# A feature-interaction tower: GpSimd's order, the place of the transposes, the order of two loads, and a second buffer of squares

**Trace summary.** The page is one execution under the profiler, slowest core; times in us unless marked ns, Lnnn a source line. Parts: engine busy times, 40 slices in busy tenths (PEclk is TensorE's granted clock), DMA queues, the critical chain, the costliest instruction groups (busy, mean ns, idle before and its releaser), DMA issues. The chain is left out here.

```text
span 1409.8 us, 14000 instructions
## 1 busy us (share of the span) xinstructions
PE 1208.0 (86%) x5048; PEld 384.3 (27%) x5048; DVE 1115.7 (79%) x533; ACT 843.5 (60%) x883; POOL 915.4 (65%) x582
## 2 busy tenths in 40 slices
PE   0796969988988989988898989988897988889998
PEld 0222222322222222322222222322222222222343
DVE  0185969989797979989798979989797979989820
ACT  0266737576665747576675747676574748676432
POOL 7756885858586786858587685858587685724300
PEclk9798989999998999999999999999998999999999
DMA  2504353442524353442534353442435353442100
GB/s 45 193 28 139 112 172 136 159 150 84 187 102 131 124 171 138 153 156 81 169 105 149 124 170 138 143 167 73 157 104 167 126 169 140 131 175 93 43 6 1
DMA packets 85554, 176.65 MB, mean 125 GB/s; under 512 B 17800, under 2 KB 64648, under 8 KB 69340
## 3 DMA queue, kind: packets, MB, share of 16 engines
q1 hardware_dynamic: 69100, 171.52, 33.3%
q0 software_dynamic: 16384, 4.23, 4.0%
HBM read 156.28 MB, written 19.41 MB: 125 GB/s over the span
## 5 line engine op out<-in xcount | busy, mean ns | idle before, releaser
L493 PE MATMUL acc<-slot,w_sb 128*64 128x512 f32 x3840 | 909.3, 622 | 31.2 <-DVE slot L403 30.5
L341 POOL DMA_INDIRECT emb<-in_tbl,ids_sb x512 | 484.4, 946 | 152.3 <-issue 147.5
L493 PEld LDWEIGHTS acc<-slot,w_sb 128*64 128x64 f32 x3840 | 272.6, 143 | 656.5 <-issue 473.6
L403 DVE TENSOR_TENSOR slot<-x_ps,rep_b 128x2048 f32<-128x2048 f32 x128 | 286.9, 2283 | 32.6 <-PE acc L493 32.6
L362 POOL TENSOR_TENSOR pool_prod<-s_sb,rep_a 128x2048 f32<-128x2048 f32 x32 | 145.7, 4554 | 246.1 <-issue 179.2
L403 DVE TENSOR_TENSOR slot<-x_ps,rep_a 128x2048 f32<-128x2048 f32 x128 | 287.0, 2285 | 19.7 <-ACT x_ps L674 18.4
L362 POOL TENSOR_TENSOR pool_prod<-s_sb,rep_b 128x4096 f32<-128x4096 f32 x32 | 286.1, 8940 | 16.5 <-ACT s_sb L665 16.5
L665 ACT ACTIVATE s_sb<-x_sb 32x1024 f32<-32x1024 f32 x256 | 270.0, 1055 | 4.2
L403 DVE TENSOR_TENSOR slot<-s_ps,rep_a 128x2048 f32<-128x2048 f32 x98 | 221.1, 2284 | 62.6 <-ACT rep_a L618 56.4
L403 DVE TENSOR_TENSOR slot<-tr,rep_a 128x2048 f32<-128x2048 f32 x62 | 139.0, 2285 | 113.6 <-issue 78.2
L493 PE MATMUL acc<-pool_prod,w_sb 128*64 128x512 f32 x768 | 177.4, 597 | 2.3 <-POOL pool_prod L362 2.3
(11 more groups left out here) (60 smaller groups left out, 259.7 us busy)
## 6 DMA issues: line engine op xcount, KB each, us to landing
rep_b<-rows_dram SPq DMA_DIRECT2D x64, 1024.0 KB, 6.7
rep_a<-rows_dram SPq DMA_DIRECT2D x62, 1024.0 KB, 7.8
rows_dram<-x0t SPq DMA_DIRECT2D x128, 128.0 KB, 2.4
emb<-in_tbl,ids_sb POOLq DMA_INDIRECT x512
partner<-rows_dram SPq DMA_DIRECT2D x60, 96.0 KB
partner<-rows_dram SPq DMA_DIRECT2D x30, 128.0 KB
partner<-rows_dram SPq DMA_DIRECT2D x60, 64.0 KB
partner<-rows_dram SPq DMA_DIRECT2D x60, 32.0 KB
```

The costliest lines, as they stand in the source:

```text
L341: nc.gpsimd.indirect_dma_start(emb[i % 2][:, m, :], None, tables[m][:, :], bass.IndirectOffsetOnAxis(ap=ids_sb[:, i % IDS, m:m + 1], axis= ...
L403: nc.vector.tensor_tensor(slots[n % NSLOT][:, :, 0:width, :], x[:, :, :].unsqueeze(2).broadcast_to([P, 2, width, CH]), rep_tiles(s, t, wid ...
L493: last = nc.tensor.matmul(bank[H * c:H * c + H, :], weight, moving[:, c, :], start=start, stop=stop)
```

**Starting point.**

| | before |
|---|---|
| median time of three runs | 1415.67 us |
| profiled execution, time / span | 1411.64 us / 1409.8 us |
| TensorE busy (PE) | 1208.0 us, 86% |
| VectorE busy (DVE) | 1115.7 us, 79% |
| ScalarE busy (ACT) | 843.5 us, 60% |
| GpSimd busy (POOL) | 915.4 us, 65% |
| mean granted TensorE clock | 0.943 |
| rep_a loads, 1024 KB each, issue to landing | 7.8 us |
| one DVE product of two tiles | 2.28 us |
| GpSimd product, layer 1 / layer 2 | 4.55 us / 8.94 us |
| one gather issued by GpSimd | 0.946 us busy, and 0.30 us between two |

**Reference program.**

```python
e = jnp.stack([tbl_0[ids[:, 0]], ..., tbl_31[ids[:, 31]]], axis=1)   # (2048, 32, 16)
x0 = xk = e
for W in (W0, W1, W2):                                             # W0 (32,32,64), W1 and W2 (32,64,64)
    xk = relu(einsum('bmd,bhd,mhk->bkd', x0, xk, W))
    outs.append(sum(xk, axis=2))
h = concatenate([concatenate(outs, axis=1), dense_ctx], axis=1)    # (2048, 208)
h = maximum(h @ W_top1 + b_top1, 0)
h = maximum(h @ W_top2 + b_top2, 0)
y = h @ W_top3
```

**Patch.** GpSimd makes layer 2's product ahead of layer 1's next one from step 3 on. The transposes stand at slot 3 of layer 2 instead of slot 4 (tile 1 at slot 0 of layer 1's step 1 instead of slot 2; tile 2 at slot 5 of layer 2 in step 2 instead of slot 2 of layer 1 in step 3). In steps with transposes ScalarE takes `x0t` and shows x ahead of keeping s. The partner loads are issued ahead of rep_a's. Step 1's squares lie in a part of `relu2`. In the start, the four rep_a tiles made on the chip use three different pairs of banks and are copied in halves, and 28 instead of 22 gathers of the second tile go ahead of the first GpSimd product.

```diff
-TURN_IN_FIRST = {1: (1, 2), 3: (2, 2)}
-TURN_IN_SECOND = {s: (s // 2 + 1, 4) for s in range(4, STEPS - 2, 2)}
+TURN_IN_FIRST = {1: (1, 0)}
+TURN_IN_SECOND = {s: (s // 2 + 1, 5 if s == 2 else 3) for s in range(2, STEPS - 2, 2)}
...
-SECOND_TILE_LEAD = 22
+SECOND_TILE_LEAD = 28
...
-        tile_banks = [x_ps, tr]
+        tile_banks = [[x_ps[:, c, :] for c in range(2)], [tr[:, c, :] for c in range(2)],
+                      [x_ps[:, c, :] for c in range(2)], [bank[:, :] for bank in acc]]
+        squares1 = relu2[0:M, :, :].rearrange("p b d -> p (b d)")[:, COLS:2 * COLS]\
+            .rearrange("p (c n) -> p c n", c=2)
+        squares_of = [squares1 if s == 1 else squares for s in range(STEPS)]
...
                 sp.wait_ge(rows_stored[0], 16 * ROWS_DMAS * (i + 1))
+                load_partner(2 * i)
                 for g in range(len(GROUPS)):
                     load_a(2 * i, g)
-                load_partner(2 * i)
                 store_rows(2 * i + 1)
...
             for s in range(STEPS):
-                if s + 1 < STEPS:
+                if s < 3:
                     products(1, s + 1)
                 products(2, s)
+                if s >= 3 and s + 1 < STEPS:
+                    products(1, s + 1)
                 gather_half(s + 4)
...
-                    pair_tile(bank, w0_own_sb[:, :], squares, True, False)
+                    pair_tile(bank, w0_own_sb[:, :], squares_of[s], True, False)
...
-            for t in range(2, A_TILES):
-                pe.wait_ge(rep_a_in[0][0], 8 * (t - 1))
-                pick(0, t, tile_banks[t % 2]).then_inc(tile_shown, 1)
+            pe.wait_ge(rep_a_in[0][0], 8)
+            pick(0, 2, tile_banks[2]).then_inc(tile_shown, 1)
             pe.wait_ge(fields_kept, 4)
+            pick(0, 3, tile_banks[3]).then_inc(tile_shown, 1)
+            pe.wait_ge(rep_a_in[0][0], 16)
+            pick(1, ROWS, [tr[:, c, :] for c in range(2)]).then_inc(partner_shown, 1)
             pe.wait_ge(rep_a_in[0][1], 16)
-            pick(1, ROWS, tr).then_inc(partner_shown, 1)
...
-                nc.scalar.activation(rep_a[0][:, t, :], tile_banks[t % 2][:, :, :].rearrange("p c n -> p (c n)"),
-                                     ACT.Copy).then_inc(rep_a_in[0][t // 2], 8)
+                for c in range(2):
+                    nc.scalar.activation(rep_a[0][:, t, CH * c:CH * (c + 1)], tile_banks[t][c],
+                                         ACT.Copy).then_inc(rep_a_in[0][t // 2], 4)
...
-                if s >= 1:
+                if s >= 2:
                     act.wait_ge(slot_used, FIRST_SLOT[0, s - 1] + 1)
+                if s == 1:
+                    act.wait_ge(w0_summed, 1)
...
-                if s > 1 and s in TURN_IN_FIRST:
-                    take_x0t(TURN_IN_FIRST[s][0])
...
                     keep_x(1, s + 1)
-                    keep_s(1, s + 1)
-                    show_x(1, s + 1, (2, s - 1))
-                if s in TURN_IN_SECOND:
+                    if s in TURN_IN_SECOND and s > 2:
+                        take_x0t(TURN_IN_SECOND[s][0])
+                        show_x(1, s + 1, (2, s - 1))
+                        keep_s(1, s + 1)
+                    else:
+                        keep_s(1, s + 1)
+                        show_x(1, s + 1, (2, s - 1))
+                if s == 2:
                     take_x0t(TURN_IN_SECOND[s][0])
```

More of the change, by code:

```diff
@@ L98, in cin @@
         partner = sb("partner", [P, 2, CH])
-        squares = sb("squares", [M, 2, CH])
+        squares = sb("squares", [M, 2, CH])[:, :, :]
         rep_a = [sb(f"rep_a{n}", [P, A_TILES, COLS]) for n in range(NA)]
@@ L481, in turn_fields, with pick @@
                 last.then_inc(fields_turned, 1)
-            def pick(half, at, bank):
+            def pick(half, at, banks):
                 for c in range(2):
-                    last = nc.tensor.matmul(bank[:, c, :], picks[:, at:at + P], fields[half][:, c, :],
+                    last = nc.tensor.matmul(banks[c], picks[:, at:at + P], fields[half][:, c, :],
                                             start=True, stop=True)
@@ L542, in _ @@
             pe.wait_ge(fields_kept, 2)
-            pick(0, ROWS, s_ps).then_inc(partner_shown, 1)
+            pick(0, ROWS, [s_ps[:, c, :] for c in range(2)]).then_inc(partner_shown, 1)
             pick(0, 0, tile_banks[0]).then_inc(tile_shown, 1)
@@ L633, in square @@
                     act.wait_ge(partner_in, partner_total[s])
-                if s >= 1:
+                if s >= 2:
                     act.wait_ge(slot_used, FIRST_SLOT[0, s - 1] + 1)
-                nc.scalar.activation(squares[:, :, :], partner_ps[s][0:M, :, :] if s < 2 else partner[0:M, :, :],
+                if s == 1:
+                    act.wait_ge(w0_summed, 1)
+                nc.scalar.activation(squares_of[s], partner_ps[s][0:M, :, :] if s < 2 else partner[0:M, :, :],
                                      ACT.Square).then_inc(squared, 1)
```

**Predicted.** VectorE was taken to set the pace, with two steps falling from 80.0 to about 72 us. 8 us times 14 is 112, the start about 5, the tail nothing: 1415.7 - 117, about 1299 us, range 1272 to 1345.

**Outcome.** Faster: a run takes 6.6% less time than it did.

The kernel took 1321.31 us (median of four runs, 1318.05 to 1325.11) beside 1415.78 us before: ratio 0.9339, 95% interval 0.9306 to 0.9373. The forecast was 1299 us in a range of 1272 to 1345.

The account below looks back on a forecast made before the run.

Parts of the forecast that it names:

- GpSimd's queue ends 6 us sooner, which covers the transposes' wait of 3.16 us for gathers and their earlier slot: In the steps, layer 2's product starts at about 617 instead of 628.14, so GpSimd's products and gathers end some 6 us sooner.
- Pattern rows ahead of rep_a skip its traffic, 5 us: In the load queue, pattern rows issued first skip rep_a's issue and up to 1 MB of its traffic, estimated at 5 us.
- 2.5 to 3 us of wait stay, a pair takes 72 us: At VectorE's product reading pattern rows and rep_a, 2.5 to 3 us of wait remain, so two steps take about 72 us.
- GpSimd's bound: In each step, GpSimd's 13.5 us of products and 20 us of gathers come close to filling it, about 34 of 34.6 us.
- The earlier slot is worth 2 us a pair: In layer 2 of the steps, the transposes' earlier place counts for 2 us, covered by GpSimd's queue ending sooner.
- VectorE sets the pace: In the steady part, VectorE's products, 2.2 us apart and 15 a step, with the sums need about 69 us per two steps.
- The start gives about 5 us: In the kernel's start, the changes there give about 5 us more, besides the 112 us from the pairs of steps.
- The way to the other side that was named: In the steps, earlier transposes meet gathers as late as now; TensorE waits 2 us more a pair, about 1430 us; slower 0.03.

**Why the prediction was right, and where it missed.**

The forecast was a large gain, 1299 us in 1272 to 1345; measured were 1321.3 us. The direction and the main mechanism were right; of the terms of the sum one failed, one was too large, and the wait left over was set too small.

**The main cause is the order of GpSimd's two products.** Undoing it alone puts the kernel back at 1391.6 us (ratio to before 0.984), and making it alone in the old kernel gives 1365.9 us (0.967), half of the whole gain. In the trace before, layer 2's inputs were kept at 616.8 us and layer 1's at 623.5; layer 1's product stood first, so GpSimd idled 11.8 us, 6.9 of them with layer 2's inputs ready, and everything behind it in the queue, the gathers too, came late:

```profile
623.61 4.56 POOL L362 TENSOR_TENSOR pool_prod<-s_sb,rep_a 128x2048 f32<-128x2048 f32 x1 [11.80 <-issue]
```

The wait of the transposes for those gathers was 43.7 us before, 1.2 us after, and 74.9 us where only the order was undone. The other half needs this one: with GpSimd's order undone, all other parts together bring 1.6%. Part of that may come from ScalarE, which now takes the transposes' result ahead of showing x and stands still while the gathers are late (VectorE waits 99.6 us for x there, 14.4 with the change); no run separates the two.

A pair of steps is a loop: from the transposes to the product that reads their rows, and from it to the next transposes. The second part fell by 6.4 us, from 57.03 to 50.66. Measured one at a time, GpSimd's order brings 3.4 us of it (in the old kernel, alone), the transposes' earlier slot 1.8 and the order of the loads 1.3 (each undone in the new kernel), together 6.5.

**"GpSimd's queue ends 6 us sooner, which covers the transposes' wait of 3.16 us for gathers and their earlier slot": right.** The transposes moved one slot forward and their wait for gathers is 1.2 us in all, instead of 43.7.

**"Pattern rows ahead of rep_a skip its traffic, 5 us": this step failed.** The pattern rows' copy came only 1.2 us sooner after the transposes (20.35 instead of 21.53; 1.6 against the kernel with the two loads swapped back), and the product that reads both came no sooner at all (23.02 instead of 22.67 us). It needs rep_a as well, which is now issued 12.7 us after the transposes instead of 7.3, as the prediction had said, and takes 9.2 us to land instead of 7.8. The whole gain of a pair, 6.0 of 79.7 us, lies behind the product, up to the next transposes. The swap is worth 2.0% all the same (1346.5 us without it), by another way, as the traces have it: the squares, made from the pattern rows, come sooner, TensorE idles less ahead of them (22.7 instead of 39.9 us) and falls less behind, and the first pairs go faster.

**"2.5 to 3 us of wait stay, a pair takes 72 us": mis-sized.** VectorE's wait for rep_a is 53.1 us over 15 pairs, 3.5 us each, its wait for x 14.4 us more, and a pair takes 73.7 us. GpSimd's bound, named as a reason for a wait, isn't what is left: it is busy 57.4 us of a pair, 67 with the 0.30 us between its 32 gathers. The 14 pairs gained 83.2 us in the two traces (72.2 in twelve, 11.0 in the first two) instead of 112, and by the traces that is the whole miss: the forecast was a gain of 117 us, the traces have 88.3 and the medians 94.5.

**"The earlier slot is worth 2 us a pair": too much.** With the transposes one slot later the kernel took 0.9% longer, and a pair 0.7 us. The earlier slot brings the next transposes 1.8 us sooner, but the earlier stores fall into the load of rep_b, and the pattern loads behind them leave 1.2 us later, counted from the transposes.

**"VectorE sets the pace": only in part.** Its work is 69.6 us of the 73.7. What sets the pair is the loop from the transposes over the stores and loads to the product and on to the next transposes: the second part stays within 0.8 us in 12 pairs, and the pair is long where the first part is. The chain of waits of the trace after (start, us, what) shows the loop's longest transfer and what follows it:

```profile
631.97 10.66 DMA rep_a<-rows_dram
...
642.75 2.30 DVE slot L409
645.10 11.13 PE acc L499 x40
```

**"The start gives about 5 us": not contradicted.** With the start as before the median was 6.3 us longer, with overlapping intervals; in its trace tile 1's transposes begin 6.2 us later than with the change and the third set 4.3 us later.

The way to the other side that was named, transposes meeting gathers as late as before, did not occur, but its mechanism exists: with GpSimd's order undone TensorE waits about 5.4 us per set of transposes, and VectorE 99.6 us in all for x behind it.

**What to carry to other kernels.**

In an in-order queue put first the work whose inputs are ready first; look at what stands behind a waiting instruction, as here the gathers, since their lateness is what cost time. Before a load is moved ahead of another, ask whether their reader needs both: then for it only the later landing counts, and a gain can come only by some other reader, here the squares. Where the time is set by a loop through several engines and transfers, measure the loop's two parts from mark to mark; a wait that is taken away inside it can show up again at the point where the paths meet, as VectorE's wait for x did as a wait for rep_a (14.4 to 3.7 us, and 53.1 to 66.8).

**What was not expected of the hardware.**

TensorE's idle time can cost twice. With rep_a loaded ahead of the pattern rows again it stood idle for 2.99 us ahead of the squares, and the 16 matmul records behind those took 6.38 us, where 16 take 3.65 us in an unbroken stretch of the trace after. The granted clock was 0.57 from 655.0 to 661.3 us, the stretch of these records, so most of them ran at the lower of its two levels, 1.2 instead of 2.4 GHz. In the trace after it was 0.66 in the 7 us behind such a wait.

The start has two courses, whatever the kernel. The first products of VectorE began at 56.00, 56.02 and 56.05 us in three traces and between 59.35 and 59.69 us in five, the kernel of before at 56.00 and the changed one at 59.51. What differs is how fast TensorE's matmuls go just before: their group into `x_ps` takes 1.88 to 2.49 us where VectorE starts early and 3.62 where it starts late. First before, then after:

```profile
49.55 1.88 PE L486 MATMUL x_ps<-x_sb,relu 32*128 32x512 f32 x4
51.26 3.48 PE L486 MATMUL tr<-x_sb,relu 32*128 32x512 f32 x4
```

```profile
51.16 3.62 PE L492 MATMUL x_ps<-x_sb,relu 32*128 32x512 f32 x4
54.57 3.62 PE L492 MATMUL tr<-x_sb,relu 32*128 32x512 f32 x4
```

So 3.5 us at this point of the two traces are chance, against the change. Little of it lasts. The run with the transposes one slot later is the changed kernel up to step 4; its first product began at 56.02 us, and tile 1's transposes 4.1 us sooner than in the trace after, but the third set only 0.5 us sooner (249.42 instead of 249.90). The record of the clock doesn't show why: for 51 to 71 us it has 0.51 before but 1.00 after, where the matmuls into `tr` take about as long. It is so in all eight traces: 0.50 or 0.51 in the three early ones, 1.00 in the five late ones.

```profile
51.00:71.00 20.00, 18.73 (x31) 6.14 (x32) 4.58 (x2) 5.16 (x6) 14.41 (x16) 0.51 0.94 336
```

```profile
51.00:71.00 20.00, 20.00 (x31) 7.44 (x31) 4.58 (x2) 6.84 (x12) 15.12 (x17) 1.00 0.94 332
```

(The columns are the stretch, its length, busy us of TensorE, its weight loads, VectorE, ScalarE and GpSimd, the granted clock, the DMA share and GB/s.) The Trainium skill, page "TensorE: Matmul & The Clock Gate", section "Part 1: The HAM clock gate (the "warmup" mystery)", warns that a trace's events of this clock have been observed to be unreliable on trn2. This pair of rows agrees, and the mean clock of 0.981 after is by that a little too high (by some 0.008, if those 20 us ran at the lower level throughout).
